# Graph attention with a residual layernorm: ScalarE's standard deviations and normalising, two masks and one mask later

### Which function is being tuned?

```
x: (8192, 128) f32      adj: (8192, 8192) f32 of 0 and 1      W: (128, 128)      a: (256,)
Wh    = x @ W
e     = leaky_relu((Wh @ a[:128])[:, None] + (Wh @ a[128:])[None, :], 0.2)
mask  = (adj > 0) | eye
alpha = softmax(where(mask, e, -9e15), axis=1)
y     = x + alpha @ Wh
out   = (y - mean(y)) / sqrt(var(y) + 1e-5)        # over the 128 features of a row
```

### Which lines change?

In ScalarE's loop over the masks, where c counts a group's masks from 0, the standard deviations of the group before are taken behind mask c = 6 and no longer behind c = 4, and the normalising comes behind c = 7 and no longer behind c = 6. The one load of the flag `is_wide`, in group 2, goes from c = 7 to c = 5. The other engines' programs stay as they are.

```diff
                 elif g > 0 and c == 3:
                     take_sums(g - 1)
-                elif g > 0 and c == 4:
-                    std_of(g - 1)
-                elif g > 0 and c == 6:
-                    normalise(g - 1, range(K))
-                elif g == LOOK and c == 7:
+                elif g == LOOK and c == 5:
                     act.wait_ge(wide_ready, 1)
                     is_wide = act.value_load(wide[0:1, 0:1], min_val=0, max_val=1)
+                elif g > 0 and c == 6:
+                    std_of(g - 1)
+                elif g > 0 and c == 7:
+                    normalise(g - 1, range(K))
             take_last_sums(0)
             std_of(NG - 1)
             take_last_sums(1)
```

### What does the profiler show before the change?

How to read it: one execution, slowest core, us unless ns; L and a number is a source line. 1 busy time by engine, 2 the same in 40 slices (tenths; PEclk the granted TensorE clock), 3 DMA queues, 4 the chain that set the end, 5 groups by cost and what they waited for, 6 DMA issues and landing times.

```text
span 937.4 us, 8084 instructions
## 1 busy us (share of the span) xinstructions
PE 918.1 (98%) x2449; PEld 446.7 (48%) x2449; DVE 896.4 (96%) x1556; ACT 511.9 (55%) x265; POOL 45.8 (5%) x94
## 2 busy tenths in 40 slices
PE   7899999999999999999999999999999999999996
PEld 6644444444444444444444444444444444444785
DVE  3799999999999999999999999999999999999995
ACT  3755575654728455473854637375472746546350
POOL 3000000000000000000000000000000000000000
PEclk8999999999999999999999999999999999999999
DMA  9999999999999999999999999999999999999800
GB/s 272 306 345 347 346 342 347 297 348 284 336 329 286 347 260 352 286 319 345 270 348 266 352 302 313 347 267 348 264 347 314 301 345 273 346 276 337 279 12 14
DMA packets 276417, 281.60 MB, mean 300 GB/s; under 512 B 10080, under 2 KB 272736, under 8 KB 276368
## 3 DMA queue, kind: packets, MB, share of 16 engines
q1 hardware_dynamic: 136496, 136.14, 50.3%
q10 hardware_dynamic: 136192, 135.55, 49.9%
q0 software_dynamic: 3680, 9.34, 2.9%
HBM read 276.76 MB, written 4.23 MB: 300 GB/s over the span
## 4 chain that ended last, share of the span: by engine, by line
PE 89%; DMA 6%; ACT 2%; DVE 1%; issue 1%; ACTq 0%; SPq 0%; DVEq 0%
PE acc L914 81%; DMA adj_sb<-in_adj_dram 5%; PE acc L923 3%; PE proj L923 3%; ACT mask_sb L421 1%; PE turned L939 1%; DMA x_sb<-in_x_dram 1%; PE proj L882 1%; PE proj L874 0%; PE turned L882 0%; ACTq L299 0%; ACT whv L454 0%; PE acc L893 0%; DVE whv L639 0%; DVE pt L626 0%
## 5 line engine op out<-in xcount | busy, mean ns | idle before, releaser
L914 PE MATMUL acc<-pt,whv 128*128 128x512 f32 x1920 | 828.0, 593 | 2.1 <-DVE pt L626 2.1
L626 DVE SCALAR_TENSOR_TENSOR pt<-rho,q,mask_t 128x512 f32<-128x512 f32 x1024 | 695.7, 744 | 8.9 <-PE acc L914 7.7
L914 PEld LDWEIGHTS acc<-pt,whv 128*128 128x128 f32 x1920 | 363.8, 190 | 454.7 <-issue 357.0
L421 ACT ACTIVATE mask_sb<-adj_sb 128x4096 uint8<-128x4096 int32 x127 | 455.9, 3610 | 113.8 <-DMA adj_sb<-in_adj_dram 108.3
L595 DVE STREAM_TRANSPOSE mask_t<-mask_sb 128x1024 uint32<-128x1024 uint32 x127 | 157.6, 1241 | 0.0
L504 ACT ACTIVATE std<-mv,eps_sb 128x4 f32<-128x4 f32 (+1 forms) x17 | 5.0, 297 | 184.5 <-DVE mv L713 184.5
L384 POOL DMA_DIRECT2D out_dram<-o_sb x60 | 29.6, 500 | 517.0 <-ACT o_sb L512 517.0
L490 ACT COPY ht<-acc 128x512 f32<-128x512 f32 x15 | 8.8, 585 | 57.6 <-PE acc L914 55.5
L923 PE MATMUL proj<-pt,whv 128*128 128x256 f32 x128 | 37.1, 379 | 0.0
L923 PE MATMUL acc<-pt,whv 128*128 128x256 f32 x128 | 37.0, 380 | 0.0
L512 ACT ACTIVATE o_sb<-y,shift,rstd 128x128 f32<-128x128 f32 x61 | 25.2, 482 | 20.0 <-DVE shift L723 20.0
(11 more groups left out here) (78 smaller groups left out, 120.3 us busy)
## 6 DMA issues: line engine op xcount, KB each, us to landing
adj_sb<-in_adj_dram ACTq DMA_DIRECT2D x256, 512.0 KB, 15.0
adj_sb<-in_adj_dram SPq DMA_DIRECT2D x256, 512.0 KB, 13.5
rho<-rho_dram POOLq DMA_DIRECT2D x15, 256.0 KB, 6.2
out_dram<-o_sb POOLq DMA_DIRECT2D x60, 64.0 KB, 5.3
x_sb<-in_x_dram SPq DMA_DIRECT2D x13, 128.0 KB, 8.9
x_sb<-in_x_dram POOLq DMA_DIRECT2D x11, 128.0 KB, 8.7
x_sb<-in_x_dram ACTq DMA_DIRECT2D x8, 128.0 KB, 9.2
out_dram<-o_sb SPq DMA_DIRECT2D x6, 32.0 KB, 1.7
```

The costliest lines, as they stand in the source:

```text
L421: nc.scalar.activation(words, bits, ACT.Relu, scale=MASK_SCALE).then_inc(mask_ready, 1)
L626: nc.vector.scalar_tensor_tensor(out=pt[:, n % PR, :], in0=rho[:, g % 2, :], scalar=q[:, t:t + 1], in1=mask_bytes[w // LU % MT + w % LU * ...
L914: nc.tensor.matmul(acc[g % 2][:, :], whv[:, t, 0:D], pt[:, n % PR, :], start=t == 0, stop=t == RT - 1).then_inc(pt_used, 1)
```

### How long did it take before?

| what | before |
|---|---|
| median of 3 runs (lowest to highest) | 938.94 us (938.19 to 949.38) |
| profiled execution: its own time, its span | 939.27 us, 937.4 us |
| TensorE matmul busy | 918.1 us (98%) |
| VectorE busy | 896.4 us (96%) |
| ScalarE busy | 511.9 us (55%) |
| DMA over the span | 281.60 MB, mean 300 GB/s |
| chain that ended last | PE 89%, DMA 6%, ACT 2% |

### What was predicted before the run?

The prediction took TensorE to set the time, its main matmuls busy 828.0 us with 2.1 us of waits. It summed 938.9 + 0.6 to about 939.5 us, range 937.8 to 942.0.

### Did it help?

New time over old: 1.0496, so slower.

The changed kernel takes 995.91 us (median of four runs, 983.42 to 1005.36) against 939.11 before; the ratio is 1.0496 with a 95% interval of 1.0346 to 1.0647, so it is about 5% slower. The times scatter: the kernel before itself took 936 to 970 us over later rounds. The profiled execution after has a span of 997.1 us (998.9 us by its own time), against 937.4.

The account below looks back on a forecast made before the run.

Parts of the forecast that it names:

- ScalarE's 184.5 us of idle time before the standard deviations: ScalarE's wait for the variances, claimed to have room for two masks, off the path that sets the end.
- a steady group: VectorE inverting the deviation at tile 34: deviation ready at 448.1, reciprocal at 455.44, over 7 us left, no wait.
- the first group normalised: Deviation there at 123.7, wanted near 122.4: VectorE waits about 1.3 us, once, partly hidden by tiles held in `pt`.
- The strongest way to a slower end: Seventh mask's loads late in all 15 groups, 1.3 us each reaching TensorE: 20 us, 959 us; slower by over 2%: 0.02.
- ScalarE has 13 us in hand in a steady group: ScalarE's slack per steady group, 13 us, claimed to speak against late loads costing 1.3 us in every group.

### Why was the prediction wrong?

The prediction was 939.5 us, with a chance of 0.97 for within 2% of before. The change took 995.91 us, in the median of four runs.

**The step that failed**: the prediction took ScalarE's 184.5 us of idle time before the standard deviations as free to fill, so that what the change takes away would lie off the path that sets the end. But ScalarE also starts half of the loads of `adj`. While it waited some 13 us for the variances, its load queue ran dry (19 packets, against 720 of SyncE's queue, in 3.5 us at the end of one such wait). In the trace before, with that stop once per group, the parts of a slot (1024 columns of a group, loaded by four DMAs) landed within 6 to 9 us from group 3 to group 13. With ScalarE kept busy, this spread grew from 11 to 25 us, and the rate sank from 347 GB/s to 258 in the stretch from 820 to 875 us, where the kernel before moves 313.

**The main cause** is this decline of the load rate, in a stream of loads that no longer stops. It is shown by an edit that stops the loads again: with the deviations as late as in the change, the normalising later still, and both load queues waiting once per group, behind the eighth mask, until all loads started had landed, the kernel took 938.5 us in the median of ten runs, none above 940.03, with 309 GB/s in the same late stretch. The late deviation by itself costs nothing that can be measured: with the deviations behind the seventh mask and the normalising straight behind them, where ScalarE still stopped (113.7 us before the normalising), the median was 938.94 us of twelve runs. Nor is it that SyncE starts its loads earlier than ScalarE: with both started together the kernel took 1004.02 us.

A stop of ScalarE alone is not a sure remedy. With a wait for the variances put back behind the fifth mask of the changed kernel the median was 958.9 us of ten runs, 37 below the change, and the trace of one of them, at 961.53 us, shows the same decline, later. Of the twelve runs with the normalising straight behind the deviations four took 956.56 to 1021.41 us, and the trace of one at 957.98 us shows 258 GB/s from 820 to 875 us, where one at 938.05 us shows 311. Of the kernels timed ten times or more, the kernel before among them, only the one that waits for landed loads kept all of its runs within about 3 us.

**Where the 60 us sit.** The late loads delay a group's fourth mask, behind which ScalarE copies the sums that TensorE needs at tile 8. TensorE waited 39.3 us there, against 2.1 before. During one such wait, of 8.11 us, the granted clock fell to its lower level, 0.50, and stayed there for some 4 us more. The two spans differ by 59.7 us: TensorE's idle time grew by 40.9 us, 37.2 of it at this place, and its busy time by 936.9 - 918.1 = 18.8 us over as many instructions. The lower clock is about that size: its mean over the span is 0.973 after and 0.994 before, an estimated 997.1 x 0.027 - 937.4 x 0.006 = 21 us of full clock, some of it lost while TensorE stood anyway. VectorE's wait for the deviation, 31.2 us in ten waits, hardly reached the main matmuls: they waited 6.8 us for `pt` in all.

**What held.** In a steady group the prediction had the deviation ready over 7 us before VectorE uses it; between 275 and 289 us it was ready 7.3 us ahead. That lasted only until the loads came late: from 568 us on VectorE waited for it, 6.17 us at most. In the first group normalised the prediction had VectorE waiting about 1.3 us, and it waited 2.01; the missing term is the issue of two loads behind the mask, 4.91 us, which outlasts the mask's 3.62. Nothing of that wait is seen on TensorE, which was busy for 55.00 of the 55 us from 105 to 160.

**The strongest way to a slower end** in the prediction named the loads, and they were at work, but it had them bring a seventh mask late in every group by the same 1.3 us, 959 us in all. What came was a decline over the whole kernel that no single group of the kernel before shows. The prediction's argument against this way, that ScalarE has 13 us in hand in a steady group, counted on the very stop that the change uses up.

**What stays open** is why loads without a stop drift apart, why they do so in some executions of one program and not in others, and why packets take longer then. In the trace after, the mean packet of 1 KB of the loads takes 52 ns in group 1 and 71 ns in group 12. A longer packet also shows where one queue moves alone, 87 ns at 211 GB/s, against 52 ns at 348 with both. The Trainium skill, "SBUF — State Buffer", section "Door 1: The DMA port swizzle", says that partitions 0 to 63 reach only half of the 16 ports and 64 to 127 the other half. SyncE's queue loads the first and ScalarE's the second. By the Trainium skill's 218 GB/s for eight ports one queue alone would move about that, an estimate; the trace, with 211, agrees. That drifting parts meet more often on the same half is argued, not shown. The Trainium skill, "DMA: Bandwidth & Descriptors", section "Why a DMA increments its semaphore by 16 and not by 1", says that the engines of one DMA finish independently; the growing spread of the landings agrees with it. No trace shows whether the longer runs of the kernel before, up to 970 us, are the same decline. Nor is it known whether the wait for the variances holds the loads less well with the late places than in the kernel before.

### What carries over to other kernels?

Before idle time of an engine is called free, ask what the engine does not start while it waits: if it starts loads, its waits also space the loads. A steady group of the trace shows no slow drift, so look at the rate over the whole span: here the kernel asks for some 314 GB/s, and the loads ran at 347 early and at 258 late. Where a deep prefetch is cut into many transfers on two queues, a wait once in a while until all have landed can cost nothing: here, once per group, it gave the time of the kernel before and kept ten runs within about 3 us.

### What did the runs show of the hardware?

- With both load queues at work the DMA engines moved 348 GB/s, with one queue, on one half of the partitions, 211. The Trainium skill, "SBUF — State Buffer", section "Can I just issue two DMAs to hit both halves?", answers no, with 6% more for two transfers than for one; here two streams on the two halves moved 65% more than one (348 / 211), and the measurement decides.
- The busy share of the DMA engines did not tell their rate: it was 1.10 at 347 GB/s and 1.11 at 258.
- In a wait of TensorE of 8.11 us the granted clock fell to 0.50 and stayed there for some 4 us behind it, so this wait cost more than its own length.
- Executions of one program can differ in what the loads reach: one took 938.05 us and moved 311 GB/s from 820 to 875 us, another took 957.98 us and moved 258.
